# One transformer block on one core: padded bias rows, setup moved, and a reordered step

### Which function is being tuned?

```python
h = layernorm(x) * (1 + ca) + sa
x = x + ga * attention(h)            # 16 heads of 8, window 32, causal, softmax
h = layernorm(x) * (1 + cb) + sb
wE = top-2 softmax of h @ gate_w, spread over 8 experts
z = gelu(h @ w1[e] + b1[e]) @ w2[e] + b2[e]
y = layernorm(h + z) * ln_g[e] + ln_b[e]
x = x + gb * sum over e of wE[e] * y
```

### Which lines change?

Bias rows b2 (two rows) and ln_b (eight rows), with the ones and the transposed weights that are multiplied with them, get 128 partitions, the others zero; GpSimd zeroes them at the start. The loads of w1 and w2 get semaphores of their own, ahead of the small loads. On VectorE the gates, w_oG, b_oG and the mean of w2 go into the front, and the bias of b2 behind h2 of step 0. On GpSimd the low part of w1 and the centring of w2 go into the front in four pieces each, and both gated ln passes into step 0 behind h2. In each step both parts of down quarter 0 come before the first turn of probabilities, quarter 1 follows split around turns 1 and 2, q is masked ahead of the second scale, and the gate's exponential follows the first exponential. The idle matmuls are counted anew.

```diff
         b2_mean = sb("b2_mean", [EXPERTS, 1])
-        b2_rows = sb("b2_rows", [2, EXPERTS, D], f32r)
+        b2_rows = sb("b2_rows", [P, EXPERTS, D], f32r)
         b2_high = sb("b2_high", [EXPERTS, D], f32r)
...
-        F_LOADS = [(w1, "w1"), (w2, "w2"), (b2, "b2"), (ln_b, "ln_b")]
+        F_LOADS = [(b2, "b2"), (ln_b, "ln_b")]
         ALL_F = 16 * (len(F_LOADS) + 1)
...
             load_pack("ffn", loaded_ffn)
+            sp.dma_start(whole(w1), t["w1"]).then_inc(loaded_w1, 16)
+            sp.dma_start(whole(w2), t["w2"]).then_inc(loaded_w2, 16)
             for dst, name in F_LOADS:
...
             sp.wait_ge(set_b2, 1)
+            sp.wait_ge(pad_s, 1)
             for row, part_of_b2 in enumerate((b2_high, b2_low)):
...
             g.memset(one[:, :], 1.0)
-            g.memset(ones[:, :], 1.0)
+            g.memset(ones[:, :], 0.0).then_inc(ones_s, 1)
+            pool.wait_ge(ones_s, 1)
+            g.memset(ones[0:2, :], 1.0)
             g.memset(hT[:, :, 0:BLK], 0.0)
...
             pool.wait_ge(set_pool, 2)
+            g.memset(b2_rows[:, :, :].bitcast(fp32), 0.0)
+            g.memset(ln_bG[:, :, :], 0.0)
+            g.memset(wexpT[:, :], 0.0).then_inc(pad_s, 1)
+            pool.wait_ge(pad_s, 1)
             for half in range(2):
...
                     pool.wait_ge(w1_hi_s, 1)
-                ee = slice(h * HALF, (h + 1) * HALF)
+                ee = slice(h * HALF // 2, (h + 1) * HALF // 2)
                 g.tensor_tensor(w1_lo[:, ee, :, :], w1[:, ee, :, :], w1_hi[:, ee, :, :].bitcast(fp32),
...
                 pool.wait_ge(w2_mean_s, 1)
-                g.tensor_tensor(w2[:, :, :], w2[:, :, :], bc(w2_mean[:, :], 2, D), ALU.subtract).then_inc(w2_s, 1)
+                for q in range(4):
+                    rows = slice(q * EXPERTS * CH // 4, (q + 1) * EXPERTS * CH // 4)
+                    g.tensor_tensor(w2[:, rows, :], w2[:, rows, :], bc(w2_mean[:, rows], 2, D),
+                                    ALU.subtract).then_inc(w2_s, 1)
...
                     pool.wait_ge(gates_s, 1)
+                    pool.wait_ge(loaded_f, ALL_F)
                 g.tensor_tensor(ln_gG[:, b, :, :], ln_g[:, :, :], bc(gates[:, b, 1, :], 1, EXPERTS), ALU.mult)
-                g.tensor_tensor(ln_bG[:, b, :], ln_b[:, :], gates[0:EXPERTS, b, 1, :], ALU.mult).then_inc(lng_s, 1)
+                g.tensor_tensor(ln_bG[0:EXPERTS, b, :], ln_b[:, :], gates[0:EXPERTS, b, 1, :], ALU.mult).then_inc(lng_s, 1)
...
                 rstd_front(n)
+                rstd_front(n + 1)
+                for h in range(4):
+                    low_w1(h)
+                set_w2()
...
                 n, f = i + 1, i - 1
-                if nxt:
+                if nxt and i > 0:
                     rstd_front(n)
...
                     coefficients(f, 0)
-                if i == 0:
-                    low_w1(0)
                 if ffn:
...
                 if i == 0:
-                    set_w2()
                     add_b_o(0)
-                    low_w1(1)
                 if nxt:
...
                     add_experts(f, 0)
-                if i == 1:
-                    gated_ln(1)
                 if att:
...
                 if i == 0:
+                    pool.wait_ge(h2_s, 1)
                     gated_ln(0)
+                    gated_ln(1)
                 if ffn:
...
                 a.activation(center_r[:, :], center[:, :], ACT.Copy)
-                act.wait_ge(loaded_f, ALL_F)
+                act.wait_ge(loaded_w1, 16)
                 a.activation(w1_hi[:, :, :, :], w1[:, :, :, :], ACT.Copy).then_inc(w1_hi_s, 1)
...
                 n, f = i + 1, i - 1
-                if ffn:
+                if i == STEPS:
                     exp_weight(f)
-                if i == STEPS:
                     square_sum(f, 0)
...
                     exp(i, 0)
+                if ffn and att:
+                    exp_weight(f)
+                if att:
                     exp(i, 1)
...
                     dve.wait_ge(lnb_done, f)
-                v.tensor_copy(wexpT[:, :], U[1][0:EXPERTS, 0:STEP]).then_inc(wT_out, 1)
+                if f == 0:
+                    dve.wait_ge(pad_s, 1)
+                v.tensor_copy(wexpT[0:EXPERTS, :], U[1][0:EXPERTS, 0:STEP]).then_inc(wT_out, 1)
...
-            def gated_out():
+            def gated_w_o():
...
+
+            def gated_b_o():
+
+                dve.wait_ge(bias_o_s, 1)
                 v.tensor_tensor(b_oG[:, :, :], bc(b_o[:, :], 1, BATCH), gates[:, :, 0, :], ALU.mult).then_inc(b_o_s, 1)
...
             def set_w2_mean():
+                dve.wait_ge(loaded_w2, 16)
                 pre.link(v.reduce_sum(w2_mean[:, :], w2[:, :, :], axis=AX))
...
                 set_gates_abs()
+                set_gates()
                 dve.wait_ge(loaded_att, 16)
+                gated_w_o()
                 mask_q(n)
                 sum_b_o()
+                gated_b_o()
                 stats_front(n + 1)
...
                 shift(n, 3)
+                set_w2_mean()
...
                     normed_front(n)
-                if i == 0:
-                    set_gates()
                 if ffn and att:
...
                     zsum(f, 1)
-                if i == 0:
-                    set_ffn_bias()
-                    set_w2_mean()
-                    gated_out()
-                if ffn and att:
-                    scale(f, 1)
                 if nxt:
                     mask_q(n)
+                if ffn and att:
+                    scale(f, 1)
                 if att:
...
                     take_h2T(i)
+                if i == 0:
+                    set_ffn_bias()
                 if ffn and att:
...
                     if i == 0:
-                        pe.wait_ge(w1_lo_s, 2)
+                        pe.wait_ge(w1_lo_s, 4)
                     pe.wait_ge(h2_s, i + 1)
...
                 if f == 0 and q == 0:
-                    pe.wait_ge(w2_s, 1)
+                    pe.wait_ge(w2_s, 4)
                     pe.wait_ge(b2_moved, 32)
...
                 turn_x(n)
-                keep_warm(6)
+                keep_warm(3)
                 proj_k(n)
...
                 bias_of_v()
-                keep_warm(6)
+                keep_warm(2)
                 pe.wait_ge(mask_s, 1)
...
                     down(f, 0, 0)
+                    down(f, 0, 1)
                 if i == 0:
-                    keep_warm(5)
+                    keep_warm(8)
                 if att:
...
                 if ffn and att:
-                    down(f, 0, 1)
+                    down(f, 1, 0)
                 if i == 0:
...
                     keep_warm_last(2)
-                if ffn and att:
-                    down(f, 1, 0)
-                if i == 0:
-                    keep_warm(1)
                 if att:
                     turn(i, 2)
+                if ffn and att:
+                    down(f, 1, 1)
                 if nxt:
...
                     values(i, 1)
-                if ffn and att:
-                    down(f, 1, 1)
-                if att:
                     turn(i, 3)
...
                     keep_warm_last(3)
+                if i == 0:
+                    keep_warm(3)
                 if att:
                     out_proj(i)
+                if i == 0:
+                    keep_warm(8)
                 if ffn and att:
```

More of the change, by code:

```diff
@@ L86, in build @@
         mask16 = sb("mask16", [P, 2, KEYS], bf16)
-        ones = sb("ones", [2, P])
+        ones = sb("ones", [P, P])
         one = sb("one", [P, 1])
@@ L90, in build @@
         table = sb("table", [P, 1])
-        ones_r = sb("ones_r", [2, P], f32r)
+        ones_r = sb("ones_r", [P, P], f32r)
         mhalf = sb("mhalf", [P, 8])
@@ L101, in build @@
         ln_gG = sb("ln_gG", [P, BATCH, EXPERTS, D])
-        ln_bG = sb("ln_bG", [EXPERTS, BATCH, D])
+        ln_bG = sb("ln_bG", [P, BATCH, D])
         stats = sb("stats", [P, TILES, 6])
@@ L136, in build @@
         wexp = sb("wexp", [P, TILES, EXPERTS])
-        wexpT = sb("wexpT", [EXPERTS, STEP])
+        wexpT = sb("wexpT", [P, STEP])
         hid = sb("hid", [P, EXPERTS, CH, STEP])
@@ L158, in build @@
         loaded_ffn, loaded_f, loaded_rest = sem("loaded_ffn"), sem("loaded_f"), sem("loaded_rest")
+        loaded_w1, loaded_w2 = sem("loaded_w1"), sem("loaded_w2")
         b2_moved = sem("b2_moved")
+        ones_s, pad_s = sem("ones_s"), sem("pad_s")
         set_pool, set_act, set_pe = sem("set_pool"), sem("set_act"), sem("set_pe")
@@ L794, in body @@
                     zsum(f, 1)
-                if i == 0:
-                    set_ffn_bias()
-                    set_w2_mean()
-                    gated_out()
+                if nxt:
+                    mask_q(n)
                 if ffn and att:
                     scale(f, 1)
-                if nxt:
-                    mask_q(n)
                 if att:
```

### Where does the old version spend its time?

One profiled execution on the slowest core, in us unless ns is written; L12 is line 12 of the kernel. 1 busy time (PEld: TensorE's weight loads), 2 busy tenths in 40 slices (PEclk: granted clock), 3 DMA queues, 4 the chain that ended last, 5 costly groups with the idle time before them and its releaser, 6 DMA issues.

```text
span 296.0 us, 7767 instructions
## 1 busy us (share of the span) xinstructions
PE 251.6 (85%) x3058; PEld 203.0 (69%) x3058; DVE 186.1 (63%) x570; ACT 158.0 (53%) x419; POOL 134.3 (45%) x245
## 2 busy tenths in 40 slices
PE   7949149898998989898989899898989898999980
PEld 3627149686876868686878687777868686777860
DVE  2599856446594668637874668465954686455065
ACT  2354304854387356935585538635783659336650
POOL 5132741028752457045722665255613570268066
PEclk9977656999999999999999999999999999999996
DMA  7910000000000000000000000000000000000000
GB/s 214 364 57 3 1 2 0 0 3 2 2 19 3 2 2 7 14 2 0 3 18 2 2 2 18 3 4 2 18 2 2 0 3 18 3 2 0 20 0 18
DMA packets 5651, 6.22 MB, mean 21 GB/s; under 512 B 336, under 2 KB 5104, under 8 KB 5360
## 3 DMA queue, kind: packets, MB, share of 16 engines
q1 hardware_dynamic: 5616, 5.74, 5.9%
HBM read 4.68 MB, written 1.05 MB: 19 GB/s over the span
## 4 chain that ended last, share of the span: by engine, by line
PE 46%; DVE 22%; ACT 16%; POOL 10%; issue 5%; DMA 1%; POOLq 0%; ACTq 0%; DVEq 0%
ACT hid L469 9%; PE z L980 9%; PE turns L843 5%; PE score L944 5%; DVE q_st L573 4%; PE score L952 4%; DVE xn L553 3%; PE turns L845 3%; ACT L447 3%; PE turns L844 3%; POOL zrstd L299 3%; DVE ypart L641 2%; POOL rstd L329 2%; PE score L1024 2%; PE score L963 2%
## 5 line engine op out<-in xcount | busy, mean ns | idle before, releaser
L469 ACT ACTIVATE hid<-turns,pack_ffn 128x256 f32<-128x256 f32 x128 | 50.5, 473 | 46.4 <-PE turns L845 46.4
L980 PE MATMUL z<-w,hid 128*128 128x128 f32 x480 | 66.6, 284 | 0.0
L980 PEld LDWEIGHTS z<-w,hid 128*128 128x128 f32 x480 | 57.5, 191 | 8.6 <-issue 8.3
L298 POOL TENSOR_SCALAR zvar<-zss 128x4 f32<-128x4 f32 x32 | 8.7, 273 | 92.1 <-DVE zss L627 81.5
L843 PE MATMUL turns<-h_hi,w_hi 128*128 128x256 f32 x128 | 40.3, 315 | 5.0 <-ACT hid L469 4.8
L312 POOL TENSOR_TENSOR ypart<-ypart 128x256 f32<-128x256 f32 (+1 forms) x60 | 36.0, 600 | 15.5 <-DVE ypart L641 12.5
L641 DVE SCALAR_TENSOR_TENSOR ypart<-z,zcoef,ln_gG 128x128 f32<-128x128 f32 x120 | 34.1, 340 | 11.8 <-POOL zcoef L303 11.8
L844 PE MATMUL turns<-h_lo,w_hi 128*128 128x256 f32 x128 | 36.5, 285 | 0.0
L845 PE MATMUL turns<-h_hi,w_lo 128*128 128x256 f32 x128 | 36.5, 285 | 0.0
L299 POOL TENSOR_TENSOR zrstd<-zvar,mhalf 128x4 f32<-128x4 f32 x32 | 32.3, 1008 | 2.7
L843 PEld LDWEIGHTS turns<-h_hi,w_hi 128*128 128x128 f32 x128 | 24.7, 193 | 9.8 <-ACT hid L469 9.5
(11 more groups left out here) (138 smaller groups left out, 459.6 us busy)
## 6 DMA issues: line engine op xcount, KB each, us to landing
w<-in_w SPq DMA_DIRECT2D x2, 1024.0 KB
out_x<-yout SPq DMA_DIRECT2D x8, 128.0 KB, 1.8
x_tokens<-in_x SPq DMA_DIRECT2D x1, 896.0 KB, 7.3
ln_g<-in_ln_g SPq DMA_DIRECT2D x1, 512.0 KB
pack_mod<-in_pack_mod SPq DMA_DIRECT2D x1, 385.0 KB, 3.0
pack_proj<-in_pack_proj SPq DMA_DIRECT2D x1, 193.0 KB, 4.4
pack_att<-in_pack_att SPq DMA_DIRECT2D x1, 130.5 KB, 4.3
x_tokens<-in_x SPq DMA_DIRECT2D x1, 128.0 KB, 3.0
```

The lines of the kernel that those rows point to most:

```text
L469: last = a.activation(hid[:, e, c, :], U[(e + 1) % 2][:, c * STEP:(c + 1) * STEP], ACT.Gelu, bias=b1[:, e, c:c + 1])
L980: last = mm(z_bank(f, q)[:, e * D:(e + 1) * D], hid[:, ee, c, tt * P:(tt + 1) * P], w2[:, ee * CH + c, :], start=False, stop=e == HALF - 1 ...
```

### What were the times without the change?

| | before |
|---|---|
| median of three runs | 299.12 us (298.89 to 300.03) |
| profiled execution | 298.0 us, span 296.0 us |
| TensorE busy | 251.6 us (85%) |
| VectorE busy | 186.1 us (63%) |
| ScalarE busy | 158.0 us (53%) |
| GpSimd busy | 134.3 us (45%) |
| mean granted TensorE clock | 0.952 |

### What was expected?

Bound by TensorE waiting for VectorE and VectorE for GpSimd at first, then by a nearly full TensorE in steady steps. 299.1 less 8 (setup) less 5.5 (steady steps) gave 285.6, predicted as 286 us, range 281 to 292.

### Did it help?

The kernel now needs 7.8% less time.

The changed kernel takes 275.94 us (median of four runs, 275.66 to 276.2), against 299.0 us before: a ratio of 0.9224 (95% interval 0.9199 to 0.9249), 23.1 us less. That is faster, as forecast, but 10 us under the predicted 286 us and outside the range of 281 to 292 us. The profiled execution took 275.96 us with a span of 274.2 us, against 296.0 us of span before.

What follows compares the result with a forecast made beforehand.

Steps and rivals of the forecast that it cites:

- So the gain is capped near its gaps: Steady steps: TensorE nearly full, so closing gaps at first turn and output projection gives about 0.8 us a step, 5.5 us.
- TensorE's total work is unchanged: Steady steps: the change takes no work off TensorE, so the gain there stays near its gaps, 5.5 us.
- Padding to 128 rows adds only memsets on an idle GpSimd and no columns: Padded bias tiles: only zeroing on GpSimd is added, no matmul columns; no time was put down for it.
- Net 8 us: Setup: 9 us from moved operations plus 1 us from a partly rising clock, less 2 us for hazards.
- the hazard: Setup: set_ffn_bias beside the ln_g passes holds take_gate, on which the second expert waits; part of 2 us off.
- two more things: Setup: w2_mean still precedes the normalisation, and the quartered w2 pass may stall it; part of the 2 us off.
- the setup's 10 us: Setup before deductions: 9 us from moved operations and the first normalisation's stall, plus 1 us from the clock.
- The strongest way to the other side: Bias setup stalls, second expert starts late in step 0, quarter delays first turn 0.5 us a step: about 302; slower 0.03.

### Why the prediction had the direction right and the size wrong

The main cause of the measured outcome is the new order in the steady steps. It closed nearly all of TensorE's large waits there: with the padding taken back the kernel still took 280.95 us, 18 us less than before, and its steady step was 29.66 us instead of 31.87 us. In the profiled executions of that kernel and the one before, 13.7 us were saved in steps 1 to 6 and 0.9 us in the last, by the order, and 2.8 us ahead of step 1, where the setup moved. The padding gave the remaining 5.0 us.

The prediction's sum had 8 us for the setup and 5.5 us for the steady steps. In the profiled executions 1.7 us came ahead of step 1 and 20.1 us behind it. The two errors have opposite signs, so the 10 us by which the total was off are less than what the larger term missed.

- **"So the gain is capped near its gaps: about 0.8 us in each of seven steps, 5.5 us."** The mechanism was right for the order, and the size of this term was off. The gaps as the prediction itself listed them are 1.0 us a step at the first turn (6.0 us over six) and 0.8 us at the output projection (5.7 us over seven): 1.8 us a step, while 0.8 us is the size of one of them. The order gave 2.2 us a step. Both gaps closed, and the normalisation's wait, 0.3 us a step before, shrank too. Each of the two moves closes its own wait: the whole quarter ahead of the first turn fills the wait for the exponential, and masking q ahead of the second scale uses the time in which VectorE waited for that scale's coefficients. With the masking put back alone the kernel took 283.58 us, with the quarters put back alone 282.3 us: 7.6 and 6.4 us, about half of the order's gain each.
- **"TensorE's total work is unchanged"; "Padding to 128 rows adds only memsets on an idle GpSimd and no columns."** This step failed: the padding was put at nothing because the columns stay the same, and it gave 5.0 us on top of the order. A matmul over 2 rows has as many columns as one over 128, but in the kernel before the next one started 0.42 us after it, and the one ahead of it took 0.33 us instead of 0.23 us. The weights of the short matmul were loaded only as it started, after 0.37 us of idling of the weight load; with 128 rows they are loaded ahead, and both pitches are 0.23 us. With 64 rows in place of 128 the kernel took 281.07 us, as without padding. The Trainium skill (TensorEngine Tiling, section Tiling Modes, Key Properties) says that a change of tiling mode drains TensorE; a drain on either side of the short matmul would look like this, and the trace agrees with it, though no run here shows the mode itself.
- **Why some 10 us less of TensorE's busy time gave only 3.5 us.** In steps 1 to 6, at a granted clock of 1.00 in all four kernels, the padding took 10.6 us of busy time off the old order (174.6 to 164.0 us) and 9.1 us off the new one (172.7 to 163.5 us), and each time the stretch got only 3.5 us shorter. The rest became waiting. In the old order TensorE's waits at the output projection, first turn and normalisation rose from 12.3 to 18.8 us between 62 and 245 us, and in the new order from 1.5 us (all at the normalisation) to 7.6 us. With shorter matmuls TensorE waits again for ScalarE's first exponential and for VectorE.
- **"Net 8 us" for the setup.** It gave 2.8 us without the padding and 1.7 us with it. The prediction named the hazard, that the b2 bias setup would run beside GpSimd's gated ln passes and hold the gate's copy, but took off 2 us for this and two more things together. TensorE waited 3.85 us and then ran 24 matmuls at the low clock, started 0.21 us apart instead of 0.12 us. With that setup moved behind the top-two selection the kernel took 269.85 us, 6.1 us under the change as made; in its profiled execution step 1 came 5.2 us earlier, and so 6.9 us earlier than before the change. So the hazard was the term most mis-sized: it cost 5.2 us, where 2 us had been taken off for all three. What was left of the setup's 10 us came to 6.9 us with the padding in place.
- **The strongest way to the other side** (about 302 us: the bias setup stalls behind GpSimd, the second expert starts late, and the quarter delays the first turn by 0.5 us a step) came in its first half, the 3.85 us stall. Its second half did not: the turn's wait fell from 1.0 to 0.4 us a step, and what it still waits for is the exponential, not the quarter.

### What carries over to other kernels?

Where one engine is nearly full, add up all its waits in one step before sizing a new order: here two moves on different engines, each of which closed one wait, gave back nearly the whole of both, and added up. Busy time taken off that engine can come back as less: here little more than a third of it did, and the rest turned into waits for the others. A matmul over few rows can cost more than its columns say; look at the start-to-start times on both sides of it, and whether its weights are loaded ahead. A small VectorE operation beside a long GpSimd pass can last until that pass ends (two of 0.2 to 0.3 us took 2.2 and 2.7 us here, while the copy of the gate's scores took 0.17 us beside the first pass once the bias setup had been moved later), so look at what such an operation holds up before it is put ahead of something on which TensorE waits.

### What did the runs show of the hardware that was not expected?

- A 512-column matmul over 2 or 64 rows, among matmuls over 128 rows, had a pitch of 0.42 us against 0.23 us over 128 rows, and the pitches on each side of it were about 0.1 us longer.
- An idle stretch of 3.85 us on TensorE was followed by some 5 us at a granted clock of 0.51. Twenty-four matmuls were 0.09 us slower each, 2.2 us in all, but step 1 came 5.21 us later than with the bias setup moved later, where TensorE has no such stall: 1.4 us more than the idle stretch. At the full clock these matmuls go at ScalarE's pace (four activations in 1.9 us), so part of the 2.2 us would have been waiting.
- The padding's zeroing on GpSimd (1.6 us of memsets) delayed the first normalisation by only 0.24 us, yet step 1 started 1.1 us later. In all five profiled kernels with 128 rows in the padded tiles, eight gate matmuls at the start took 2.05 or 2.06 us, at a granted clock that the rows give as 1.00; in the three with 2 or 64 rows they took 1.14 us. The time of the zeroing is not the cause: with 64 rows it took 1.6 us as well, and step 1 started at 52.84 us, no later than the 53.09 us without any. Why is open; no run isolated it.
